# The chain's GpSimd queue: the eight fetches for two steps ahead move ahead of the float8 layer's products

**Trace summary.** The page is one execution under the profiler, slowest core; times in us unless marked ns, Lnnn a source line. Parts: engine busy times, 40 slices in busy tenths (PEclk is TensorE's granted clock), DMA queues, the critical chain, the costliest instruction groups (busy, mean ns, idle before and its releaser), DMA issues. The chain is left out here.

```text
span 4026.1 us, 45043 instructions
## 1 busy us (share of the span) xinstructions
PE 2099.5 (52%) x8359; PEld 1104.5 (27%) x8360; DVE 2276.1 (57%) x3312; ACT 1065.4 (26%) x1937; POOL 1718.1 (43%) x1938
## 2 busy tenths in 40 slices
PE   0000012288788789992321157777344445387776
PEld 0000002144444445551111033333222223232222
DVE  6568873177777774114576467887577777311111
ACT  0010000143433432110101056666344444211110
POOL 0005542544444442005327546665667776322222
PEclk9999995599888989996655589999766666688888
DMA  8786766523232333215743255545642221276654
GB/s 213 172 181 136 152 171 266 195 84 115 91 120 94 120 107 133 70 57 143 252 174 119 84 184 180 166 153 164 164 124 76 69 55 29 62 211 180 183 175 125
DMA packets 229969, 558.46 MB, mean 139 GB/s; under 512 B 75261, under 2 KB 100478, under 8 KB 222596
## 3 DMA queue, kind: packets, MB, share of 16 engines
q1 hardware_dynamic: 144868, 317.70, 25.1%
q0 software_dynamic: 60976, 187.20, 15.9%
q10 hardware_dynamic: 24048, 52.70, 5.5%
HBM read 636.95 MB, written 289.52 MB: 230 GB/s over the span
## 5 line engine op out<-in xcount | busy, mean ns | idle before, releaser
L1444 PE MATMUL tiles_ps_g<-tiles_wgu,tiles_xgT 128*128 (+1 forms) x2056 | 722.3, 494 | 5.0 <-DVE tiles_mid L1539 2.2
L1462 PE MATMUL tiles_ps_y<-tiles_wd,tiles_midT 128*128 (+2 forms) x1222 | 509.7, 534 | 5.5
L1444 PEld LDWEIGHTS tiles_ps_g<-tiles_wgu,tiles_xgT 128*128 128x128 f32 (+2 forms) x2056 | 322.7, 164 | 254.9 <-issue 167.2
L1795 POOL TENSOR_TENSOR all_hT<-all_hT 128x512 f32<-128x512 f32 x192 | 245.6, 1300 | 304.9 <-DVE all_hT L1753 301.1
L1486 ACT ACTIVATE tiles_xgT<-tiles_ps_x 128x512 bf16<-128x512 bf16 (+2 forms) x353 | 196.7, 557 | 555.3 <-PE tiles_ps_x L1432 544.7
L1412 POOL DMA_DIRECT2D l_y_rows<-tiles_y x289 | 168.5, 583 | 366.9 <-DVE tiles_y L1550 347.2
L732 POOL DMA_INDIRECT l_x_rows<-send_rows,send_picked x208 | 212.8, 1023 | 140.5 <-DVE send_picked L700 77.4
L1444 PE MATMUL tiles_ps_u<-tiles_wgu,tiles_xgT 128*128 x776 | 266.4, 486 | 0.0
L1536 DVE RECIPROCAL tiles_den<-tiles_den 128x192 bf16<-128x192 bf16 x192 | 259.8, 1353 | 6.6
L1432 PE MATMUL tiles_ps_x<-all_ident,tiles_xg 128*128 128x128 f32 (+1 forms) x644 | 101.1, 287 | 307.6 <-DMA tiles_xg<-l_x_rows 167.1
L1539 DVE TENSOR_TENSOR tiles_mid<-tiles_sil,tiles_ps_g 64x192 f32<-64x192 f32 x64 | 22.2, 346 | 356.3 <-ACT tiles_sil L1498 341.1
(11 more groups left out here) (304 smaller groups left out, 4513.9 us busy)
## 6 DMA issues: line engine op xcount, KB each, us to landing
tiles_wgu<-l_gate_up SPq DMA_DIRECT2D x97, 1536.0 KB
tiles_wd<-l_down SPq DMA_DIRECT2D x97, 768.0 KB
tiles_wgu<-l_gate_up_bf SPq DMA_DIRECT2D x192, 384.0 KB
l_x_rows<-route_zeros SPq DMA_DIRECT2D x24, 2048.0 KB, 29.1
tiles_wgu<-in_l_gate_up SPq DMA_DIRECT2D x64, 768.0 KB
tiles_wd<-l_down_bf SPq DMA_DIRECT2D x192, 192.0 KB
l_gate_up<-unpack_gate_up_out ACTq DMA_DIRECT2D x68, 384.0 KB
tiles_xg<-l_x_rows SPq DMA_DIRECT2D x97, 256.0 KB, 3.1
```

What stands on the lines that cost most here:

```text
L1444: last = pe.matmul(ps[b][:, 0:hi - lo], xgT[t.j][:, kt, :], home(wgu, at, kt)[:, lo:hi], start=kt == 0, stop=kt == CT - 1)
L1462: last = pe.matmul(ps_y[t.j % 2][:, :], midT[t.j][:, c, :], home(wd, at, c), start=c == 0, stop=c == IC - 1)
L1795: add = lambda a, b: pool.tensor_tensor(a, a, b, ALU.add).then_inc(self.sums, 1)
```

**Old kernel.**

| | us |
|---|---|
| median of 3 runs | 4031.47 (4020.13 to 4032.34) |
| profiled execution | 4027.86, span 4026.1 |
| PE / DVE / ACT / POOL busy over the span | 2099.5 / 2276.1 / 1065.4 / 1718.1 |
| 3160 to 3260 us, busy in those 100 us: PE / DVE / ACT / POOL | 46.02 / 78.58 / 39.72 / 78.16 |
| first store of `send` (L921) in two consecutive steps starts at | 3140.15 and 3176.55 |
| wait of `send` (L921) for DVE's L1216 over the chain | 40.3, 4 times |
| wait of DVE's range (L1156) for POOL's product (L915) over the chain | 1.0, once |

**Computes.**

```python
# layer 1: 64 experts, top 8; the last step for a token
out = jnp.einsum('tke,tk->te', unsorted, routing_weights)      # 8 expert rows, weighted
# layer 2: _L2_ffn_ref, float8 rounding of rows, inner width 1408
qx, sx, sc = _reorder_quantize_x(xf, up_reorder_index)
g = _qlinear(qx, sx, sc, w_gate, up_reorder_index, out_idx=down_reorder_index)
u = _qlinear(qx, sx, sc, w_up, up_reorder_index, out_idx=down_reorder_index)
t = jax.nn.silu(g) * u
qt, st, sct = _reorder_quantize_x(t, down_reorder_index)
y = _qlinear(qt, st, sct, w_down, down_reorder_index)
# layer 3: router, top 8 of 64, rows sent to expert slots
wts, idx = jax.lax.top_k(jax.nn.softmax(x @ router_w.T), 8)
```

**Change tried.** In each step POOL issues the eight fetches of `gather(step + 2)` before the products of `middle(step - 1)`, where they came between `middle` and `send`. All waits and all instructions stay.

```diff
@@ -927,10 +927,10 @@
             gather(1)
             for step in range(TT + 2):
+                if real(step + 2):
+                    gather(step + 2)
                 if real(step - 1):
                     middle(step - 1)
-                if real(step + 2):
-                    gather(step + 2)
                 if step == 2:
                     pool.wait_ge(filled, 32)
                 if real(step - 2):
```

**Estimate beforehand.** The prediction took DVE to bound each chain step, with POOL nearly as busy. A net loss of 0.3 to 1.5 us a step in some 11 steps made 3 to 16 us, most likely 7, giving 4038 us, range 4022 to 4057.

**After the run.** The edit cost 0.57% of the run time.

| | before | after |
|---|---|---|
| median, us | 4020.03 (4011.05 to 4032.34, 8 runs) | 4041.48 (4031.57 to 4055.61, 8 runs) |
| ratio of after to before | | 1.0057, 95% interval 1.0038 to 1.0075 |
| profiled execution, us | 4027.86, span 4026.1 | 4049.16, span 4047.0 |
| DVE / POOL busy over the span | 2276.1 / 1718.1 | 2294.4 / 1711.6 |
| last range of t (TENSOR_REDUCE chain_tmax) starts at | 3450.42 | 3470.93 |

The kernel is slower by about 0.6%. The step of the table is the distance between two starts of DVE's range of t. Ahead of the chain nothing differs: in the first 2860 us DVE is busy for 1767.3 us before and 1768.3 after. The last range of t comes 20.5 us later and the span is 20.9 us longer, so the loss lies in the chain. From the first range of t to the last the chain takes 531.5 us before and 550.6 after.

What follows compares the result with a forecast made beforehand.

Steps and rivals of the forecast that it cites:

- What sets the pace: In the chain, DVE sets a step of 36.4 us; its range of t never waits for POOL's products, 5.4 us to spare.
- When the products come: On POOL, the moved gather takes about 10.5 us, then products 8 to 10 us, overrunning the slack by up to 1 us.
- A closed loop on POOL: Send, gather and products outlast DVE's loop if products end 2 us or more late; 2.5 us in 11 steps gives 4059 us.
- The stretch of DVE: DVE's sum wholly beside products adds about 0.7 us a step; the mixing operation ahead of them takes off 0.4.
- How many steps pay: Some 11 chain steps pay; the first two have idle POOL time for the gather, the last ones no gather.
- The time: Whole kernel: 4038 us, range 4022 to 4057, from a loss of 3 to 16 us, most likely 7.
- The likeliest class: Whole kernel's time within 0.3% of before, chance 0.53, against 0.12 for faster and 0.35 for slower.

**Why the prediction was near in kind and too small in size.**

The main cause of the measured loss (4020.03 to 4041.48 us, ratio 1.0057) is that POOL's eight elementwise products of a step now run beside DVE's sum over the eight fetched rows, and DVE's operations with both inputs in SBUF take longer beside a product. With the fetches put back in their old place and the products merely held until the sum begins, the kernel took 4042.95 us (ratio 1.0058); with products one column wide the two orders took 3987.94 and 3987.45 us. Six of the sum's seven links went from 97.4 to 113.0 us busy over the chain.

- **What sets the pace: right in the steady steps.** The prediction took DVE's queue as the limit of a step and POOL's products as having 5.4 us to spare. In the changed kernel DVE waits for POOL's products 4.1 us in all of the chain (1.0 before), and in no steady step.
- **When the products come: right.** Fetches of about 10.5 us, products of 8 to 10 us behind them, ending about when DVE wants them: measured 9.8 and 10.0 us, ending 0.6 us before DVE's range of t begins.
- **A closed loop on POOL, the way to a larger loss: not met.** In it send, fetches and products would take longer than DVE's step, and DVE would wait. Here it is POOL that waits for DVE, 5.91 us in a step. How late products look was seen when the changed kernel held them until the sum was over: DVE waits 6.00 us a step, and the kernel took 4063.07 us.
- **The stretch of DVE: the term that was mis-sized.** The prediction added 0.7 us a step for the sum beside the products and took off 0.4 for the mixing operation. Measured in one step: six links from 6.32 to 7.74 us and the seventh from 0.75 to 1.30, so +1.97; mixing 1.04 to 0.68, close to the forecast. It overlooked the scaling that opens the sum (1.14 to 0.48, a gain) and the selection of experts (0.23 to 0.93, a loss). Net +1.65 us, above the forecast span of 0.3 to 1.5. The prediction read the six links as 1.05 us each, half beside products. One by one three of them took 1.30 and three 0.75, so a link beside a product costs 0.55 more; for the three others and the seventh that is 2.2 us, not 0.7.
- **How many steps pay: right but for the first tile.** Eleven steps of 37.6 us (the first of them 38.2) stand where 35.3 and 36.4 alternated, and the chain's last range of t comes 20.5 us later. Eleven times 1.65 is 18 us. The prediction had idle time of POOL cover the fetches of the first two steps; in the changed kernel DVE waits 3.14 us for the products of the first tile.
- **The time: in the range by luck.** 4038 was forecast with 7 us of loss on a base of 4031.47; the base proved 4020.03 over more runs and the loss 21.5 us, above the forecast 3 to 16. The two misses offset each other. The likeliest class, within 0.3%, did not come about.

The Trainium skill, "SBUF — State Buffer", "Who interferes with whom", says that a DVE instruction with two SBUF inputs contends with a GpSimd instruction that reads SBUF, and that one with at most one SBUF input, outside the two-port modes, doesn't. The traces agree for both kinds. The links and the selection have two inputs in SBUF and are stretched. The scaling of g, with one input in PSUM, is 584 ns in the mean in both orders, though in the steady steps only the old one has products beside it (as at 3158.45, with a product from 3158.51 on); and the search for the largest eight (MAX8), with one input in SBUF, takes 0.23 us beside a product and beside a fetch. The scaling that opens the sum has one tensor input in SBUF and is stretched all the same (0.48 to 1.14 us); in which mode it runs, no run here shows.

**What to carry to other kernels.**

An instruction that nobody waits for can still cost time: before moving work on GpSimd, look at what VectorE does at the new place, and in which memory its inputs lie. Elementwise work of GpSimd belongs beside VectorE operations that read PSUM or that wait for others; issuing fetches belongs beside the SBUF-to-SBUF ones, where the links kept their 0.75 us. That is what these runs suggest; none of them tried a placement of the products that is better than the old one. Take the price of an overlap from single instructions, beside the other engine's work and away from it (1.30 and 0.75 us here), not from a merged row's mean.

**What the runs showed of the hardware.**

- A 128x512 link of the sum (0.75 us beside fetches) and a 128x352 product on POOL (0.93 us alone) run one to one when side by side, each pair of them in about 1.33 us: neither hidden in each other nor in sequence (1.68 us). Product starts at 3171.83, 3174.50 and 3177.16 are 2.66 us apart for two products. Both sides pay: a link takes 1.30 us there and a product 1.25 to 1.37.
- A small operation can pay for a whole large one: the 64-column selection, 0.23 us, took 0.93 us when it began just after a product of 0.93 had, in the changed kernel and in the one with held products alike. That factor of 4 is the largest seen.
- The opening scaling of the sum (bf16 in, float32 out) takes 0.48 us beside fetches and 1.14 us beside a product.
- Beside fetches a link keeps its 0.75 us, but the fetch does not always keep its own time: in the step of the kernel before, POOL's issue of an indirect fetch took 1.22 to 1.29 us beside the links (3164.66 to 3169.04) and 0.95 us right after them.
